# PE's tile loop 40 instructions later in its program, and the queries kept once in DRAM

## The chip, the core and the metric
The kernel runs on one core of a Trainium2 chip. The metric is device microseconds of one execution. All times in this document are microseconds (us) unless marked ns. The core's compute engines are TensorE (PE, with its weight loads listed apart as PEld), VectorE (DVE), ScalarE (ACT) and GpSimd (POOL). SyncE (SP) issues every DMA of this kernel.

## The reference
Two graph layers over N = 4096 nodes with 256 features and a dense 4096 x 4096 adjacency matrix.

```python
def _L0_gnn_ref(node_matrix, adjacency_matrix, Wks, Wqs, Wvs, Wo):
    adj = jnp.maximum(adjacency_matrix, eye)
    q = jnp.einsum('nd,hdk->hnk', node_matrix, Wqs)      # 8 heads of 64
    k = jnp.einsum('nd,hdk->hnk', node_matrix, Wks)
    v = jnp.einsum('nd,hdk->hnk', node_matrix, Wvs)
    scores = jnp.einsum('hqk,hmk->hqm', q, k) * kd ** (-0.5)
    scores = scores + IDENTITY_BIAS * eye - MASK_VAL * (1.0 - adj)
    att = jax.nn.softmax(scores, axis=-1)
    return jnp.einsum('hqm,hmk,hko->qo', att, v, Wo)

def _L1_gnn_ref(h, adj, W_neigh, b_neigh, W_self, b_self):
    adj_norm = adj / (jnp.sum(adj, axis=1, keepdims=True) + 1e-05)
    out = (adj_norm @ h) @ W_neigh.T + b_neigh + h @ W_self.T + b_self
    return jax.nn.relu(out)

x = _layernorm(x + _L0_gnn_ref(x, adj, ...))
x = _layernorm(x + _L1_gnn_ref(x, adj, ...))
```

## The kernel before, in words
Each engine has a program of its own (one block per engine in the source), and the engines meet only at semaphores.

**Prologue.** `x` is transposed on PE (L568) and multiplied by the query, key and value weights. ScalarE evicts the high f16 half of each result (`high_planes`, L832), VectorE the low half (L1022, L1025), both into `stage`, which has two slots used in turn. SyncE then stores the queries from `stage` to a DRAM tensor `q_tiles` (64 DMAs, L299) and the keys from `stage` to `kstack` in on-chip memory (16 DMAs, L321). `q_tiles` holds room for 2 x 64 rows for each tile: the queries are written to the first 64 rows, and two DMAs from DRAM to DRAM (L311) copy them to the second 64 rows, since both halves of the partitions need the same queries. SyncE waits for these copies (`q_doubled`), then loads the queries of tile 0 (`load_q`, L305), and only then issues the key stores. ScalarE may begin its seventh pass of eight (the third of the keys) when the stores of the first pair of keys have landed (`pair_out`, value 576). The values are projected last (L603).

**First layer.** The rows are cut into T = 32 tiles of 128, and each tile has 8 heads. One slot of the schedule is one head of one tile. In it PE does, in this order: 8 transposes of probabilities (`turn`, L637), 8 score matmuls of the head two slots ahead (L619), 4 transposes, 8 value matmuls (L648), 16 value matmuls on blocks that a DMA transposed (`cross_values`, L665), 4 score matmuls, 8 and 16 value matmuls, 4 score matmuls, 8 value matmuls and 8 more on another DMA-transposed part (`half_values`, L657). The first slot of a tile also has `turn_att` of the tile before (L674), the second slot its output projection (`project`, L682). DVE adds the mask to the scores (L1062) and makes low halves (L1074), ACT does the exponentials (L855), high halves (L874) and planes (L862, L869) and evicts the low part of the result once a slot (L880), POOL makes planes (L505, L511, L517) and, in slots 4 to 6 of each tile, the mask of the next tile (L491). SyncE issues five DMA transposes a slot (L341, L345, L351), four 512 KB pieces of the next adjacency rows a tile, and `load_q` for each half of the heads of the next tile (`next_q`, in slots 3 and 7). PE's tile 0 is written out, tiles 1 to 30 are a hardware loop (`pe.Fori(1, T - 1)`), and tile 31 is written out again. Thus the loop runs 30 times and its branch is taken 29 times.

**Second layer.** 32 tiles again, of adjacency transposes (L777) and aggregation matmuls (L788). PE has a second hardware loop there.

**PE's program as a list of instructions.** The compiled program of PE before the change has 6,859 instructions of 64 bytes, numbered here from 0. The body of the tile loop is 2,494 to 4,098 (1,605 instructions, of which 1,488 are matmuls and weight loads and the rest register arithmetic and the branch, which is number 4,098). The first 21 of them, to 2,514, are the 8 transposes with their 8 weight loads and 5 register instructions. Number 2,515 is the weight load of the first score matmul. The second loop's body is 6,395 to 6,649. These numbers are a count over the compiled list, not a view of the profile.

Of the kernel before, what the change touches and what calls it, by code (L numbers as in the profile page):

```python
# [5 lines left out]
P = 128  # L6
# [12 lines left out]
F16 = mybir.dt.float16  # L19


def gnn_two_layers(nc, x, adj, Wks, Wqs, Wvs, Wo, W_neigh, b_neigh, W_self, b_self, out):
# [12 lines left out]

    N, D = x.shape
    H, _, KD = Wks.shape
    T = N // P
    DC = D // P
# [4 lines left out]
    HH = H // 2  # L44
# [14 lines left out]
    scratch = nc.dram_tensor("x_plus_attention", [N, D], F32, kind="Internal").ap()  # L59


    q_tiles = nc.dram_tensor("q_tiles", [T, 2, 2 * KD, 2, HH, P], F16, kind="Internal").ap()

    with ExitStack() as ctx:
        def sb(name, shape, dt):
            return ctx.enter_context(nc.sbuf_tensor(name, shape, dt))

        def sem(name):
            return ctx.enter_context(nc.semaphore(name))
# [10 lines left out]
        q_sb = sb("q_sb", [P, 2, 2, HH, P], F16)  # L80
# [106 lines left out]
        def later(g, n):  # L187

            return not isinstance(g, int) or g >= n
# [9 lines left out]
        const_ready, const_step = sem("const_ready"), sem("const_step")  # L199
# [1 line left out]
        xT_filled, xT_emptied = sem("xT_filled"), sem("xT_emptied")  # L201
        kv_filled, kv_hi, kv_lo = sem("kv_filled"), sem("kv_hi"), sem("kv_lo")
        pair_out = [sem(f"pair_out_{i}") for i in range(2)]
        q_doubled, q_loaded = sem("q_doubled"), [sem(f"q_loaded_{i}") for i in range(2)]

        scores_ready, masked_ready, neg_max_ready = (
            sem("scores_ready"), sem("masked_ready"), sem("neg_max_ready"))
# [44 lines left out]
        OUT_COUNT = (0, 256, 512, 576, 640)  # L252
# [11 lines left out]
        def _(sp):  # L264
# [29 lines left out]
            for j in range(PAIRS):  # L294
                sp.wait_ge(kv_lo, (j + 1) * NS)
                tiles = slice(j * T // 4, (j + 1) * T // 4)
                for h in range(H):
                    for s in range(2):
                        sp.dma_start(q_tiles[tiles, h // HH, 0:KD, s, h % HH, :].rearrange("t k n -> k t n"),  # L299
                                     stage[(h % 2) * KD:(h % 2 + 1) * KD, j % 2, s,  # L300
                                           (h // 2) * CHUNK:(h // 2 + 1) * CHUNK].rearrange(
                                               "k (t n) -> k t n", n=P)).then_inc(pair_out[j % 2], 16)

            def load_q(t, part):
                sp.dma_start(q_sb[:, part].rearrange("p s h n -> p (s h n)"),  # L305
                             q_tiles[t, part].rearrange("k s h n -> k (s h n)")).then_inc(q_loaded[part], 16)

            for i in range(2):
                sp.wait_ge(pair_out[i], OUT_COUNT[2])
            for part in range(2):  # L310
                sp.dma_start(q_tiles[:, part, KD:2 * KD].rearrange("t k s h n -> t (k s h n)"),  # L311
                             q_tiles[:, part, 0:KD].rearrange("t k s h n -> t (k s h n)")).then_inc(q_doubled, 16)
            sp.wait_ge(q_doubled, 32)
            for part in range(2):
                load_q(0, part)

            for j in range(PAIRS):
                for s, ready in enumerate((kv_hi, kv_lo)):
                    sp.wait_ge(ready, (PAIRS + j + 1) * NS)
                    for e in range(2):  # L320
                        sp.dma_start(kstack[s * KD:(s + 1) * KD, 2 * j + e, :],  # L321
                                     stage[e * KD:(e + 1) * KD, j % 2, s, :]).then_inc(pair_out[j % 2], 16)

            sp.wait_ge(kv_filled, 2 * PAIRS * NS + T)
            for half in range(2):
# [37 lines left out]
            def next_q(t, part):  # L363
                wait_apart(sp, scores_ready, (t * H + (part + 1) * HH) * NC)
                load_q(t + 1, part)
# [188 lines left out]

        @block.tensor
        def _(pe):
            pe.wait_ge(const_ready, 1)

            QT = T // 4

# [33 lines left out]
            n = PAIRS * NS  # L594
# [16 lines left out]

            def scores(g, h, t, c):
                if c == 0 and h % HH == 0:
                    pe.wait_ge(q_loaded[h // HH], 16 * (t + 1))
                if later(g, 1) or c >= 2:
                    pe.wait_ge(masked_ready, g * NC + c - 1)
                for part in range(2):
                    for b in range(CHUNK // SUB):
                        mm = pe.matmul(score_ps[c % 2][:, b, :], q_sb[:, h // HH, part, h % HH, :],  # L619
                                       kstack[:, h, c * CHUNK + b * SUB:c * CHUNK + (b + 1) * SUB],  # L620
                                       start=(part == 0), stop=(part == 1), skip_group_check=True)
                mm.then_inc(scores_ready, 1)
# [391 lines left out]
        def _(dve):  # L1014
# [82 lines left out]

            def slot(t, h):
                g, _, _ = head(t, h, 0)
                g1, h1, _ = head(t, h, 1)  # L1100
                g2, h2, t2 = head(t, h, 2)
# [186 lines left out]
```

## Time and profile before

| what | us |
|---|---|
| median of 3 runs | 3149.95 (3124.57, 3149.95, 3151.66) |
| the profiled execution's own time | 3156.8 |
| its span, first to last instruction | 3155.1 |
| PE busy in the span | 2869.7 (91%) |
| ACT busy | 2290.8 (73%) |
| DVE busy | 2112.0 (67%) |
| POOL busy | 1845.4 (58%) |

The mean granted TensorE clock was 0.952 of full speed. Times in rows count from the start of the span. A view of waits names, for each group of instructions, what ended the idle time before it. "issue" there is idle time for which the profile shows no other engine or DMA as the cause. A view of an engine's timeline gives start, length, line, operation and count, and in brackets the idle time before it.

### The profile page before, as it was taken

What the parts mean: (1) busy time and instruction counts of PE and PEld (TensorE: products, weight loads), DVE (VectorE), ACT (ScalarE), POOL (GpSimd) and SP (SyncE); (2) the same over time, 40 slices, a digit from 0 to 9 for tenths busy, and PEclk for the clock granted to TensorE, in tenths of its full rate; (3) what the DMA queues carried; (4) which work ended last, traced back from release to release, by engine and by line L of the source; (5) the groups of instructions that cost most, each with busy time, mean ns of one, the idle gap of its engine ahead of it and who ended that gap; (6) DMA issues with size and microseconds to landing.
All of it is one profiled execution on the core that took longest, in us unless ns stands there. A gap on an engine that the chain in (4) does not pass through costs nothing.

```text
span 3155.1 us, 84187 instructions
## 1 busy us (share of the span) xinstructions
PE 2869.7 (91%) x26632; PEld 2043.8 (65%) x26632; DVE 2112.0 (67%) x4551; ACT 2290.8 (73%) x3970; POOL 1845.4 (58%) x1350
## 2 busy tenths in 40 slices
PE   8799888998899999988899998898889988989999
PEld 4347666666667766666666666666666666755555
DVE  3267676777777777776777777776767776755555
ACT  3258777777777777777788777777777777855664
POOL 0027676777777777767667777766767776720000
PEclk9899999999999999999999999999999999999999
DMA  7939999999999999999999999999999999973764
GB/s 191 236 66 181 159 164 163 169 165 169 167 168 165 166 170 172 171 170 165 164 171 170 168 169 165 166 168 163 166 165 168 169 169 166 161 206 148 268 244 171
DMA packets 1453863, 542.75 MB, mean 172 GB/s; under 512 B 1397872, under 2 KB 1423728, under 8 KB 1448304
## 3 DMA queue, kind: packets, MB, share of 16 engines
q1 hardware_dynamic: 1453552, 537.85, 89.5%
q8 instruction: 287, 4.70, 0.6%
q14 instruction: 24, 0.20, 0.0%
HBM read 176.95 MB, written 25.17 MB: 64 GB/s over the span
## 4 chain that ended last, share of the span: by engine, by line
PE 56%; SPq 16%; issue 11%; DMA 9%; POOL 5%; ACT 2%; DVE 0%; POOLq 0%; ACTq 0%; DVEq 0%
PE banks L619 17%; PE banks L665 8%; DMA crossT<-prob 7%; PE banks L788 7%; PE banks L637 7%; PE banks L648 6%; SPq L341 5%; SPq L345 5%; POOL prob L511 3%; PE banks L574 2%; SPq L351 2%; PE banks L657 2%; PE banks L777 2%; PE banks L682 2%; ACT prob L855 2%
## 5 line engine op out<-in xcount | busy, mean ns | idle before, releaser
L1062 DVE CUSTOM_DVE_ANT_0 prob<-banks,addmask 128x1024 f32<-128x1024 f32 x1024 | 1249.0, 1220 | 582.0 <-PE banks L619 407.1
L511 POOL TENSOR_TENSOR prob<-prob,flank 128x1024 f16<-128x1024 f32 x512 | 1087.9, 2138 | 164.6 <-ACT flank L862 136.1
L855 ACT ACTIVATE prob<-prob,neg_max 128x1024 f32<-128x1024 f32 x1024 | 1166.0, 1141 | 7.2 <-DVE neg_max L1069 7.2
L619 PE MATMUL banks<-kstack,q_sb 128*128 128x512 f16 x4096 | 1072.4, 397 | 63.3 <-issue 60.3
L619 PEld LDWEIGHTS banks<-kstack,q_sb 128*128 128x128 f16 x4096 | 392.1, 101 | 417.8 <-issue 126.4
L665 PE MATMUL banks<-vstack,crossT 128*128 128x128 f16 x8192 | 554.3, 222 | 85.0 <-DMA crossT<-prob 84.8
L874 ACT ACTIVATE probT<-banks 128x512 f16<-128x512 f32 x768 | 451.7, 588 | 226.6 <-PE banks L637 208.2
L505 POOL CAST flank<-prob 128x1024 f16<-128x1024 f32 x256 | 265.3, 1036 | 593.2 <-ACT prob L855 569.8
L1074 DVE TENSOR_TENSOR probT<-banks,probT 128x512 f16<-128x512 f32 x768 | 523.9, 682 | 112.3 <-ACT probT L874 103.5
L665 PEld LDWEIGHTS banks<-vstack,crossT 128*128 128x128 f16 x8192 | 488.0, 99 | 96.2 <-DMA crossT<-prob 95.6
L637 PE MATMUL banks<-ident,prob 128*128 128x128 f32 x3072 | 451.8, 283 | 95.1 <-issue 88.5
L648 PEld LDWEIGHTS banks<-vstack,probT 128*128 128x128 f16 x6144 | 419.4, 100 | 131.4 <-issue 8.8
L648 PE MATMUL banks<-vstack,probT 128*128 128x128 f16 x6144 | 480.3, 222 | 1.8 <-DVE probT L1074 1.8
L637 PEld LDWEIGHTS banks<-ident,prob 128*128 128x128 f32 x3072 | 362.1, 145 | 169.5 <-issue 106.3
L862 ACT ACTIVATE flank<-prob 128x1024 f16<-128x1024 f32 x256 | 270.4, 1056 | 187.8 <-DMA crossT<-prob 186.5
L517 POOL TENSOR_TENSOR prob<-prob 128x512 f16<-128x512 f32 x256 | 296.7, 1159 | 137.1 <-ACT prob L869 136.6
L788 PE MATMUL banks<-vstack 128*128 128x512 f16 x1024 | 241.2, 379 | 0.0
L855 ACT ACTIVATION_READ_ACCUMULATOR prob<-prob,neg_max 128x1 f32 x1024 | 197.0, 192 | 0.0
L880 ACT ACTIVATE row_low<-banks,inv_sum 128x64 f32<-128x64 f32 x256 | 78.6, 307 | 120.6 <-PE banks L657 118.9
L869 ACT ACTIVATE prob<-prob 128x512 f16<-128x512 f32 x256 | 158.3, 618 | 0.0
L657 PE MATMUL banks<-vstack,halfT 128*128 128x128 f16 x2048 | 158.1, 221 | 0.0
L788 PEld LDWEIGHTS banks<-vstack 128*128 128x128 f16 x1024 | 95.0, 98 | 91.6
(88 smaller groups left out, 1862.2 us busy)
## 6 DMA issues: line engine op xcount, KB each, us to landing
flank<-in_adj_dram SPq DMA_DIRECT2D x128, 512.0 KB, 4.5
addmask<-in_adj_dram SPq DMA_DIRECT2D x16, 2048.0 KB, 7.7
flank<-in_adj_dram SPq DMA_DIRECT2D x16, 2048.0 KB, 9.3
q_sb<-q_tiles SPq DMA_DIRECT2D x64, 256.0 KB, 3.1
q_tiles<-vstack SPq DMA_DIRECT2D x64, 128.0 KB, 2.5
kstack<-vstack SPq DMA_DIRECT2D x16, 512.0 KB, 8.9
crossT<-flank SPq DMA_TRANSPOSE x512, 3.5
crossT<-prob SPq DMA_TRANSPOSE x512, 3.4
```

The costliest lines, as they stand in the source:

```text
L511: pool.tensor_tensor(low_plane(h, i), prob[:, h % 2, first:first + CHUNK], high_plane[:, i, :], ALU.subtract).then_inc(plane_low_ready[i], 1)
L517: pool.tensor_tensor(planes[:, 1, :], prob[:, h % 2, HALF * SUB:(HALF + 1) * SUB], planes[:, 0, :], ALU.subtract).then_inc(half_low_ready, 1)
L619: mm = pe.matmul(score_ps[c % 2][:, b, :], q_sb[:, h // HH, part, h % HH, :], kstack[:, h, c * CHUNK + b * SUB:c * CHUNK + (b + 1) * SUB], ...
L637: mm = pe.transpose(bank_of(k)[:, b * P:(b + 1) * P], prob[:, h % 2, m * P:(m + 1) * P], ident[:, :])
L648: mm = pe.matmul(av_ps, probT[:, k, b, part, :], vstack[:, h, TURNED[k] * BS + b, :], start=(k == 0 and b == 0 and part == 0), stop=False)
L665: mm = pe.matmul(av_ps, crossT[:, i, part, b, :], vstack[:, h, CROSS[i] * CB + b, :], start=False, stop=False)
L788: mm = pe.matmul(banks[:, 4 + i, :], adjT[i][:, m * P:(m + 1) * P], gsplit[:, m].rearrange("p s d -> p (s d)"), start=(m == 0), stop=(m == ...
L855: act.activation(cols, cols, ACT.Exp, bias=neg_max[:, h % 2:h % 2 + 1], accum_out=chunk_sum[:, h % 2, c:c + 1]).then_inc(exp_ready, 1)
L862: act.activation(high_plane[:, 0, :], prob[:, h % 2, 2 * CHUNK:3 * CHUNK], ACT.Copy).then_inc(plane_high_ready[0], 1)
L874: act.activation(probT[:, k, :, 0, :], bank_of(k).rearrange("p (b q) -> p b q", b=BS), ACT.Copy).then_inc(hi_ready, 1)
L1062: dve.tensor_tensor_reduce(prob[:, h % 2, cols], score_ps[c % 2].rearrange("p b n -> p (b n)"), addmask[:, cols], 1.0, LOWEST, ALU.add, AL ...
L1074: dve.tensor_tensor(probT[:, k, :, 1, :], bank_of(k).rearrange("p (b q) -> p b q", b=BS), probT[:, k, :, 0, :], ALU.subtract).then_inc(lo_ ...
```

## The change
PE executes 81 waits for `const_ready` at its start in place of one. These take 40 more instructions in its program, so everything after them, the tile loop included, lies 40 instructions later. The queries are stored once in `q_tiles`, which loses its second 64 rows, and `load_q` loads the same rows twice, onto partitions 0 to 63 and 64 to 127, with one DMA each. The two copies from DRAM to DRAM and the wait for them are gone. The load of tile 0's queries now stands behind the stores of the keys. PE's wait for the queries counts 32 for each load in place of 16.

```diff
-    q_tiles = nc.dram_tensor("q_tiles", [T, 2, 2 * KD, 2, HH, P], F16, kind="Internal").ap()
+    q_tiles = nc.dram_tensor("q_tiles", [T, 2, KD, 2, HH, P], F16, kind="Internal").ap()
...
-        q_doubled, q_loaded = sem("q_doubled"), [sem(f"q_loaded_{i}") for i in range(2)]
+        q_loaded = [sem(f"q_loaded_{i}") for i in range(2)]
...
-                        sp.dma_start(q_tiles[tiles, h // HH, 0:KD, s, h % HH, :].rearrange("t k n -> k t n"),
+                        sp.dma_start(q_tiles[tiles, h // HH, :, s, h % HH, :].rearrange("t k n -> k t n"),
...
             def load_q(t, part):
-                sp.dma_start(q_sb[:, part].rearrange("p s h n -> p (s h n)"),
-                             q_tiles[t, part].rearrange("k s h n -> k (s h n)")).then_inc(q_loaded[part], 16)
-
-            for i in range(2):
-                sp.wait_ge(pair_out[i], OUT_COUNT[2])
-            for part in range(2):
-                sp.dma_start(q_tiles[:, part, KD:2 * KD].rearrange("t k s h n -> t (k s h n)"),
-                             q_tiles[:, part, 0:KD].rearrange("t k s h n -> t (k s h n)")).then_inc(q_doubled, 16)
-            sp.wait_ge(q_doubled, 32)
-            for part in range(2):
-                load_q(0, part)
+
+                for e in range(2):
+                    sp.dma_start(q_sb[e * KD:(e + 1) * KD, part].rearrange("p s h n -> p (s h n)"),
+                                 q_tiles[t, part].rearrange("k s h n -> k (s h n)")).then_inc(q_loaded[part], 16)
 
             for j in range(PAIRS):
                 for s, ready in enumerate((kv_hi, kv_lo)):
...
                         sp.dma_start(kstack[s * KD:(s + 1) * KD, 2 * j + e, :],
                                      stage[e * KD:(e + 1) * KD, j % 2, s, :]).then_inc(pair_out[j % 2], 16)
+
+            for part in range(2):
+                for i in range(2):
+                    sp.wait_ge(pair_out[i], OUT_COUNT[2])
+                load_q(0, part)
...
-            pe.wait_ge(const_ready, 1)
+
+
+            for _ in range(81):
+                pe.wait_ge(const_ready, 1)
...
-                    pe.wait_ge(q_loaded[h // HH], 16 * (t + 1))
+                    pe.wait_ge(q_loaded[h // HH], 32 * (t + 1))
```

## Rows read from the trace of the kernel before

**Rows 1.** The chain that ended last, shares of the span

```profile
PE 56%; SPq 16%; issue 11%; DMA 9%; POOL 5%; ACT 2%; DVE 0%; POOLq 0%; ACTq 0%; DVEq 0%
```

**Rows 2.** Waits by engine, 330 to 2730 us: waiter, cause, us in total, times, longest

```profile
PE banks L637 <- issue: 88.5, 29, 3.7
...
PE banks L665 <- DMA crossT<-prob: 79.0, 54, 4.1
...
PE banks L619 <- issue: 60.3, 29, 2.7
```

**Rows 3.** PE's timeline where the loop's branch is taken the first time

```profile
369.86 1.09 PE L637 MATMUL banks<-ident,prob 128*128 128x128 f32 x8 [3.09 <-issue]
373.38 3.59 PE L619 MATMUL banks<-kstack,q_sb 128*128 128x512 f16 x8 [2.43 <-issue]
376.76 1.06 PE L637 MATMUL banks<-ident,prob 128*128 128x128 f32 x4
...
379.53 1.03 PE L619 MATMUL banks<-kstack,q_sb 128*128 128x512 f16 x4
```

**Rows 4.** PE's timeline where tile 31, written out behind the loop, begins

```profile
2725.27 1.04 PE L637 MATMUL banks<-ident,prob 128*128 128x128 f32 x8
2726.15 1.89 PE L619 MATMUL banks<-kstack,q_sb 128*128 128x512 f16 x8
2727.87 0.60 PE L637 MATMUL banks<-ident,prob 128*128 128x128 f32 x4
...
2729.65 1.03 PE L619 MATMUL banks<-kstack,q_sb 128*128 128x512 f16 x4
...
2734.06 1.04 PE L637 MATMUL banks<-ident,prob 128*128 128x128 f32 x8
```

**Rows 5.** Window behind the branch: length, PE, PEld, DVE, ACT, POOL busy, PEclk, DMA share, GB/s

```profile
373.40:376.70 3.30, 3.30 (x8) 1.24 (x9) 1.07 (x1) 0.48 (x2) 2.29 (x2) 0.50 0.74 221
```

**Rows 6.** DMA queues over the whole span: packets, MB, share of 16 engines

```profile
q8 instruction: 287, 4.70, 0.6%
```

**Rows 7.** DMA queues from 449 to 532 us, one round of the loop

```profile
q8 instruction: 9, 0.15, 0.7%
```

**Rows 8.** DMA queues, 2940 to 3100 us, in the second loop: the only row

```profile
q1 hardware_dynamic: 5274, 41.32, 69.9%
```

**Rows 9.** Windows of tiles 1 and 0, columns as in rows 5

```profile
287.60:366.50 78.90, 72.81 (x751) 55.45 (x749) 58.33 (x125) 63.65 (x115) 57.67 (x43) 0.96 1.03 172
...
215.90:287.60 71.70, 67.67 (x733) 51.30 (x733) 56.48 (x117) 62.48 (x114) 59.23 (x43) 1.00 1.05 177
```

**Rows 10.** The chain in order of time, round two: PE's output projection

```profile
472.96 1.78 PE banks L682 x8
```

**Rows 11.** SyncE's timeline in the prologue: start, length, line

```profile
87.49 1.30 SPq L311 DMA_DIRECT2D q_tiles<-q_tiles  x2
115.71 0.82 SPq L305 DMA_DIRECT2D q_sb<-q_tiles  x2
116.57 36.81 SPq L321 DMA_DIRECT2D kstack<-vstack  x16
```

**Rows 12.** ACT's timeline in the prologue

```profile
99.82 0.60 ACT L832 ACTIVATE vstack<-banks 128x512 f16<-128x512 f32 x1 [1.12 <-PE banks L574]
129.02 4.03 ACT L832 ACTIVATE vstack<-banks 128x512 f16<-128x512 f32 x8 [28.60 <-DMA kstack<-vstack]
```

**Rows 13.** PE's timeline in the prologue

```profile
130.39 17.00 PE L574 MATMUL banks<-prob,wreg 128*128 128x512 f32 x32 [16.88 <-DVE vstack L1025]
147.22 13.90 PE L603 MATMUL banks<-wreg,prob 128*128 128x512 f32 x32
```

**Rows 14.** The tile q_sb: its loads, ns min/median/max, first and last start

```profile
L305 SPq DMA_DIRECT2D q_sb<-q_tiles x64: 332/337/530, 115.7 to 2729.5; - x64
```

**Rows 15.** The first work of PE

```profile
6.91 3.52 PE L568 MATMUL banks<-ident,vstack 128*128 128x128 f32 x16 [6.91 <-DMA vstack<-in_x_dram]
```

**Rows 16.** SyncE's timeline inside the loop's first round

```profile
289.78 2.33 SPq L351 DMA_TRANSPOSE halfT<-prob  x1
```

## The prediction, made before the changed kernel ran
> **What bounds the kernel now.** I read the page first: PE is busy 91% of the span and the chain that ended last is mostly PE, with 11% "issue" [rows 1]. Issue is time for which no engine is to blame, so I asked for the waits of the tile loop. PE has two of them that occur exactly 29 times each: 88.5 us ahead of L637 and 60.3 us ahead of L619 [rows 2]. The loop's branch is taken 29 times, so both belong to it. The timeline of one such place shows the order: PE stops 3.09 us at the loop's first instruction, does 8 transposes, stops 2.43 us again before the first score matmul, and then runs at half speed for a while: the 8 score matmuls reach from 373.38 to 376.76 (3.38 us) and the next group from 376.76 to 379.53 (2.77 us) [rows 3]. Where tile 31 begins without a branch, the same groups take 1.72 us (2726.15 to 2727.87) and 1.78 us (2727.87 to 2729.65), with no stop, and the whole first slot takes 8.79 us (2725.27 to 2734.06) [rows 4]. The clock granted over the slow stretch was 0.50, the lower level (1.2 of 2.4 GHz), after the two stops [rows 5]. One branch so costs 88.5 / 29 = 3.05, plus 60.3 / 29 = 2.08, plus (3.38 - 1.72) + (2.77 - 1.78) = 2.65: 7.8 us of PE's time, and 29 of them 226 us.
>
> **Where the two stops come from.** The DMA queues hold instruction fetches: 287 packets, 4.70 MB, 16.4 KB each, so 256 instructions of 64 bytes [rows 6]. One round of the loop has 9 of them [rows 7], and the second layer's loop has none [rows 8]. So a loop can keep its instructions, and this one doesn't. The second stop lies between instructions 2,514 and 2,515, at the same place every round; I take it for a border between two blocks of 256. Borders then lie at 2,515, 2,771 and so on to 4,051: seven inside the body 2,494 to 4,098, hence eight blocks, and with the block fetched ahead beyond the end nine, which is the nine of the row. The first pass through 27 blocks without the first two adds some 26, and 26 + 29 x 9 = 287 also agrees with the page [rows 6]. At the branch PE first waits for the block with the loop's start, executes its 21 instructions, and waits again for the next block. The second loop (6,395 to 6,649) has one border inside (6,611), so two blocks and one ahead, and these three stay in place [rows 8].
>
> **The shift by 40.** Seen from the code, borders move 40 instructions ahead: 2,475, 2,731, ... 4,011, 4,267. The border that stood 21 instructions into the body now lies before it. Six are left inside, so the loop has seven blocks, and eight with the one ahead. My forecast is that eight are held where nine are not: oldest out first, nine blocks in a store for eight miss every time, eight never. The rows bound the store only from 3 (the second loop) to 8 (nine blocks missed), so this is the step with the least behind it; a store is likely made for a power of two, which leaves 4 and 8, and I choose 8 since the longest programs are PE's. The second loop keeps one border inside (6,571) and changes nothing.
>
> The Trainium skill, page "Runtime: NRT & Kernel Launch", section "Instruction fetch mechanics", gives 16 KiB blocks and 2,048 instructions for PE's store, which would be eight blocks; the trace agrees on the block size (16.4 KB) and no run here shows the store's size. The same section also says the store is only two lines and that a taken branch out of this two-page window forces a fetch. By that rule the loop would miss after the change as well, as in the first rival below. The trace does not agree with it: by that rule the second loop's three blocks should miss too, and there is no fetch in it [rows 8].
>
> **What of the 226 us is gained.** A stop of PE is also time in which the others catch up, so I look at tiles that began without one. The mean tile of the loop from 366.5 to 2725.27 us is 81.3 us. Taking the entry slot at its unstopped 8.79 us in place of about 16.8 (7.8 to 8.1 less) gives 73.4. Tile 0 took 71.7 us [rows 9], without the projection of a tile before (1.78 us on PE [rows 10]), so 73.5 with it; but tile 1, the only loop tile entered without a branch, took 78.9 at a DMA share of 1.03 [rows 9]. PE's waits for DMA transposes already take 79.0 us in 54 places [rows 2]; with PE earlier there will be more. Lower bound 73.4, upper 78.9; I take 75.5, close to the mean of the three (75.3). So 81.3 - 75.5 = 5.8 us x 29 = 168 us; between 70 and 229.
>
> **The queries.** SyncE issues the two copies at 87.49 and is held until 115.71, and only then stores keys, from 116.57 [rows 11]. ACT has finished its sixth pass at 100.4 and waits 28.60 us for the first pair's stores until 129.02 [rows 12], 12.5 us after their issue. PE stands 16.88 us for it, and its next 32 matmuls take 17.00 us where 32 of the same shape take 13.90 just after [rows 13]: 20.0 us in all. Without the copies the first pair's stores go out when its pass is done, about 86.7 (eight evictions 1.72 apart before the sixth pass), and land at 86.7 + 12.5 = 99.2, before ACT wants them at 101.5. The next pair's go out at 101 and land by 113.5, ACT wanting them at 115. So the whole 20 us goes; at worst half, if the stores land later behind the query stores. The later load of tile 0's queries is hidden by the value projections. What is late next is the last key stores: ACT waits for them before it evicts values, by the same 12.5 us, and PE covers that with eight banks of work (the 32 matmuls of 13.90 us).
>
> **Costs added.** SyncE issues 64 more loads, 0.34 us each [rows 14], 21.6 us of its own time, nearly all of it beside PE's work. It is in order, and behind a load stand DMA transposes, so some comes through: SyncE has 16% of the chain [rows 1]. Bounds 0 and 22 us, taken 3. The 40 instructions at the start lie beside PE's wait for its first input until 6.91 us [rows 15] and would have to take 0.17 us each to show: 0; without that cover up to 7 us, once. Bytes loaded stay the same, and 8 MB of copies vanish.
>
> **Sum.** 3156.8 (profiled) - 168 - 20 + 3 = 2972. The profiled run was 7 us above the median of the runs, so 2965 against 3149.95. Own range: 3150 - 229 - 20 = 2901 to 3150 - 70 - 10 + 10 = 3080.
>
> **Rivals.**
> *A smaller store.* The loop still fetches every block, eight a round. For: the rows only say at least 3. Against: nothing but the choice above. It would still gain: the block beyond the end is asked for 87 instead of 47 instructions before the branch, about 1 us earlier at PE's pace, and behind the branch 237 instructions lie before the next border instead of 21, so the second stop (2.08 us) goes. About 3.1 us x 29 = 90: 3150 - 90 - 17 = 3043.
> *The gain is absorbed.* The tile is set by the circle of DMA transposes, POOL and ACT, and PE's stops only fill its slack. For: tile 1 at 78.9 us, SyncE's 16%. Against: the slots after the entry run at PE's own pace. The loop gives 0 to 20: about 3125. The same time comes if the border isn't where I put it and the change doesn't move the loop off a block.
> *SyncE's queue sets the pace, slower.* A DMA issue usually takes 0.34 us here but a transpose's can take 2.33 when the queues are full [rows 16]. If each of the 62 extra loads inside the tiles took that, with transposes behind it on the path, that is 62 x 2.33 = 144 us; with the prologue's 20 off and no loop gain 3274. It decides from the point where SyncE has no slack left in slots 3 and 7; it turns the sum positive only if the loop gives less than 124 us. Against: existing loads never took over 0.53 [rows 14].
>
> **Numbers.** Forecast 0.78, smaller store 0.11, absorbed 0.08, queue 0.03. A change under about 1% can't be told from none here. Faster by over 1% (below 3118): 0.78 + 0.11 + a little of the absorbed case = 0.91; within 1% 0.06; slower 0.03. Range for 8 in 10: 2895 to 3075, which holds the smaller store too.
>
> **What would show it.** Right: instruction fetches fall from 287 to about 26; the issue waits ahead of L637 and L619 vanish; the first slot of each tile takes about 8.8 us; no half speed behind it; more waits of PE and ACT for crossT; ACT's 28.60 us wait gone and the first scores 20 us earlier. Wrong: eight fetches a round and one stop left (smaller store), stops gone but tiles still near 81 us (absorbed), or SyncE's chain share up and waits for DMA after slots 3 and 7 (queue).

## The result, and the profile after

| | before | after |
|---|---|---|
| median, us | 3149.17 (4 runs, 3124.57 to 3151.66) | 2830.6 (4 runs, 2826.19 to 2834.94) |
| ratio, 95% interval | | 0.8991 (0.8938 to 0.9044) |
| profiled execution, its span | 3156.8, 3155.1 | 2833.68, 2831.9 |
| mean granted clock of it | 0.952 | 0.996 |

The kernel is 318.6 us faster. I had forecast 2965, a gain of 185, and my range ended at 2895. The direction and the mechanism held, the size didn't.

The fetches come first, from the DMA queues over the whole span (packets, MB, share). 287 have become 27; I had said about 26 [rows 6].

```profile
q8 instruction: 27, 0.44, 0.1%
```

The chain that ended last in the kernel after, shares of the span. "issue" has gone from 11% to 7% [rows 1]. The shares of SPq (16% to 19%) and POOL (5% to 6%) have risen.

```profile
PE 57%; SPq 19%; issue 7%; DMA 7%; POOL 6%; ACT 3%; POOLq 0%; DVE 0%; ACTq 0%; DVEq 0%
```

PE's timeline where the loop's branch is taken the first time, the place that answers to [rows 3]. Neither stop is there. The 8 score matmuls reach from 352.87 to 354.59 (1.72 us, was 3.38), which is full speed, and the slot from 351.99 to 360.77 is 8.78 us long.

```profile
351.54 0.61 PE L658 MATMUL banks<-vstack,halfT 128*128 128x128 f16 x8
351.99 1.04 PE L638 MATMUL banks<-ident,prob 128*128 128x128 f32 x8
352.87 1.89 PE L620 MATMUL banks<-kstack,q_sb 128*128 128x512 f16 x8
354.59 0.60 PE L638 MATMUL banks<-ident,prob 128*128 128x128 f32 x4
...
360.77 0.50 PE L638 MATMUL banks<-ident,prob 128*128 128x128 f32 x3
```

The waits from 310 to 2450 us of the kernel after: waiter, cause, us in total, times, longest. No wait of PE's L638 or L620 for "issue" is listed any more. I had expected more waits for the transposed blocks with PE earlier. PE's have more than halved instead, from 79.0 us in 54 places [rows 2] to 34.0 in 36. This line is the first sign that more was won than the stops. For the others it is mixed: ScalarE's waits for the same transposes went from 169.2 us in 94 places to 138.3 in 120, GpSimd's from 17.4 in 17 to 54.5 in 47.

```profile
PE banks L666 <- DMA crossT<-prob: 34.0, 36, 4.2
```

Windows of one tile of the kernel after, the first for tile 2, the second for one in mid-loop (columns as in [rows 5]). My lower bound for a tile was 73.4 us. Tile 2 is below it already.

```profile
351.90:424.20 72.30, 70.16 (x752) 53.68 (x750) 58.33 (x125) 63.05 (x113) 57.58 (x42) 1.00 0.97 187
...
1000.00:1070.60 70.60, 69.60 (x751) 53.80 (x750) 57.95 (x127) 63.62 (x115) 57.66 (x43) 1.00 0.97 191
```

From here on I use a table worked out from PE's timelines: the mean length of each slot over tiles 2 to 30, between the ends of the `half_values` groups that close the slots. Slot 0 is the one behind the branch.

```
us               slot 0    1      2     3     4     5      6     7    tile
before            16.86  10.13   8.34  8.34  8.35  8.96  11.86  8.50  81.33
after              8.79  10.22   8.34  8.34  8.36  8.40   9.57  8.64  70.65
shift alone (e1)   8.79  10.13   8.34  8.34  8.35  8.34   9.44  8.64  70.37
```

A tile is 10.68 us shorter: 8.07 in slot 0, and 0.56 + 2.29 = 2.85 in slots 5 and 6, with slots 1 and 7 giving back 0.23. Times 29 that is 310 us. Tile 1, entered without a branch, takes 78.97 us against 78.90 before: it was never like the others. A slot's mean comes from one profiled execution of each kernel; the changed kernel in a second one (e15 below) gives 70.63 for the tile.

In the prologue, the SyncE timeline of the kernel after. The stores of the keys start at 88.10 instead of 116.57 and the queries are loaded behind them, four loads for two [rows 11].

```profile
88.10 46.53 SPq L314 DMA_DIRECT2D kstack<-vstack  x16
134.76 4.66 SPq L307 DMA_DIRECT2D q_sb<-q_tiles  x4
```

PE's timeline of the same stretch. The 16.88 us wait [rows 13] is gone. The first score matmuls start at 185.60; they started at 204.40 before, so the prologue gives 18.8 us.

```profile
79.56 49.09 PE L575 MATMUL banks<-prob,wreg 128*128 128x512 f32 x114
128.48 13.90 PE L604 MATMUL banks<-wreg,prob 128*128 128x512 f32 x32
...
185.60 1.90 PE L620 MATMUL banks<-kstack,q_sb 128*128 128x512 f16 x8 [1.42 <-DVE vstack L1030]
```

The loads of the tile q_sb: 128 issues at a median of 532 ns, where 64 took 337 [rows 14].

```profile
L307 SPq DMA_DIRECT2D q_sb<-q_tiles x128: 478/532/1879, 134.8 to 2405.0; - x128
```

### The profile page after: what moved, and what is told of

Its sections match the earlier page's. It is cut to its first block, busy times and chain, and to the rows that moved or that the text cites. A ratio compares the mean times of both kernels' runs of the same rounds, so it can differ in the third digit from the quotient of the medians.

```text
span 2831.9 us, 84348 instructions
## 1 busy us (share of the span) xinstructions
PE 2755.3 (97%) x26632; PEld 1992.6 (70%) x26632; DVE 2103.6 (74%) x4551; ACT 2288.3 (81%) x3970; POOL 1844.4 (65%) x1350
## 3 DMA queue, kind: packets, MB, share of 16 engines
q1 hardware_dynamic: 1454416, 529.47, 88.7%
## 4 chain that ended last, share of the span: by engine, by line
PE 57%; SPq 19%; issue 7%; DMA 7%; POOL 6%; ACT 3%; POOLq 0%; DVE 0%; ACTq 0%; DVEq 0%
PE banks L620 16%; PE banks L666 8%; PE banks L789 8%; SPq L343 7%; PE banks L638 6%; SPq L339 6%; PE banks L649 6%; DMA crossT<-prob 4%; POOL prob L509 4%; PE banks L575 4%; SPq L349 2%; ACT prob L856 2%; PE banks L778 2%; PE banks L658 2%; DMA flank<-in_adj_dram 2%
## 5 line engine op out<-in xcount | busy, mean ns | idle before, releaser
L620 PE MATMUL banks<-kstack,q_sb 128*128 128x512 f16 x4096 | 1012.0, 380 | 3.0 <-DVE vstack L1030 1.4
L620 PEld LDWEIGHTS banks<-kstack,q_sb 128*128 128x128 f16 x4096 | 382.0, 98 | 317.4 <-DVE chunk_max L1063 4.5
L666 PE MATMUL banks<-vstack,crossT 128*128 128x128 f16 x8192 | 543.2, 219 | 42.0 <-DMA crossT<-prob 41.3
L666 PEld LDWEIGHTS banks<-vstack,crossT 128*128 128x128 f16 x8192 | 478.2, 98 | 50.6 <-DMA crossT<-prob 50.4
L649 PEld LDWEIGHTS banks<-vstack,probT 128*128 128x128 f16 x6144 | 407.9, 98 | 125.7 <-DVE wreg L1090 2.0
L649 PE MATMUL banks<-vstack,probT 128*128 128x128 f16 x6144 | 469.0, 219 | 1.6 <-DVE probT L1075 1.6
L638 PE MATMUL banks<-ident,prob 128*128 128x128 f32 x3072 | 430.7, 274 | 5.9 <-ACT prob L856 2.5
L638 PEld LDWEIGHTS banks<-ident,prob 128*128 128x128 f32 x3072 | 346.0, 140 | 67.2 <-ACT prob L856 17.3
```

The lines of the kernel that those rows point to most:

```text
L638: mm = pe.transpose(bank_of(k)[:, b * P:(b + 1) * P], prob[:, h % 2, m * P:(m + 1) * P], ident[:, :])
L649: mm = pe.matmul(av_ps, probT[:, k, b, part, :], vstack[:, h, TURNED[k] * BS + b, :], start=(k == 0 and b == 0 and part == 0), stop=False)
L666: mm = pe.matmul(av_ps, crossT[:, i, part, b, :], vstack[:, h, CROSS[i] * CB + b, :], start=False, stop=False)
```

## The experiments

### One half of the change at a time
The first takes the kernel before and only lengthens PE's program; the second takes the kernel after and only removes that.

```diff
e1_shift_only (from the kernel before)
-            pe.wait_ge(const_ready, 1)
+            for _ in range(81):
+                pe.wait_ge(const_ready, 1)

e2_queries_only (from the kernel after)
-            for _ in range(81):
+            for _ in range(1):
```

> The kernel before with only the 81 waits (40 instructions), queries stored, doubled and loaded as before. Instruction fetches fall to 27 as after the whole change, and the first slot of a tile takes 8.79 us. Theory A (the entry stop itself also caused part of the delay in slots 5 and 6 of the tile before the change): mean tile 70.7 us as after the change, time 2831 + 20 (prologue) = 2851. Theory B (the new form of the query loads removed that delay): mean tile 73.4 us, the old tile less 8 us, time 2851 + 30 x 2.7 = 2932.

> The changed kernel with one wait in place of 81, so the tile loop lies where it was. 287 fetches minus none. Theory A: mean tile 81.3 us, as before, time 3149 - 20 = 3129. Theory B: mean tile 81.3 - 2.7 = 78.6, time 3129 - 81 = 3048.

Measured: e1 2841.4 us, ratio 0.8999 (0.8982 to 0.9016), 27 fetches. e2 3149.74 us, ratio 0.9979 (0.9957 to 1.0002), 287 fetches. The shift is nearly the whole of the gain, and the tile of 70.37 us in e1 rules out that the new loads shortened slots 5 and 6 (theory B, 73.4). e2 came out 21 us above the 3129 I had expected. In e1, ACT's timeline still has the wait for the key stores, so the prologue's part belongs to the queries:

```profile
130.66 4.03 ACT L833 ACTIVATE vstack<-banks 128x512 f16<-128x512 f32 x8 [28.80 <-DMA kstack<-vstack]
```

In e2 the prologue gains 18.6 us (the first slot ends at 205.8, was 224.4) and the loop hands much of it back: a tile of the profiled execution takes 82.11 instead of 81.33. Beside the shift the same loads cost 70.65 - 70.37 = 0.28 us a tile. I had put them at 3 us in all; they are 0.28 x 30 = 8 beside the shift. In the loop that fetches, the profile says 0.78 x 29 = 23, but e2's profiled execution (3160.95 us) was 11 us slower than its median. By the ratio of all its executions e2 gained 7 us (14 to none), which leaves some 12 (5 to 19) for the loads.

### Where the border is, and how many blocks are held
In the kernel after, only the number of waits differs. Two waits make one instruction, so 41 of them are a shift of 20 instructions, 45 of 22, 411 of 205 and 425 of 212.

```diff
-            for _ in range(81):
+            for _ in range(41):     # e3_shift_20
+            for _ in range(45):     # e4_shift_22
+            for _ in range(411):    # e5_shift_205
+            for _ in range(425):    # e6_shift_212
```

> The changed kernel with 41 waits: a shift of 20 instead of 40, which leaves the block border one or two instructions inside the loop's body. Theory (border 21 to 22 instructions behind the loop's start before the change, store of eight blocks): nine blocks a round are fetched as before, 287 in all, the two stops of an entry lie back to back, and the time is that of the queries alone, 3129, give or take 20. If the border lies elsewhere: 2831 as after the change.

> The changed kernel with 45 waits: a shift of 22, two instructions more than in the run with 20. Theory: the border now lies at or just ahead of the loop's first instruction, 27 fetches in all and 2831, as with 40. If gain grows gradually with the shift rather than at a border: about halfway, 2980.

> The changed kernel with 411 waits, a shift of 205. By the border found between 20 and 22, the loop then begins 183 instructions into its first block and its branch stands 4 instructions ahead of the eighth block. Theory (eight blocks held, counted by where the branch stands): 27 or 28 fetches, tiles of 70.7 us, and 2831 plus up to 10 us for the longer start. If PE reads far enough ahead of the branch to enter the next block: 9 fetches a round again and about 3130.

> The changed kernel with 425 waits, a shift of 212: the branch stands 3 instructions behind the border, so the loop touches eight blocks again and nine with the one ahead. Theory: 9 fetches a round, some 288 in all, a stop at the entry and a second one 66 instructions behind it that is shorter than 2.08 us since more work lies before it; tiles near 80 us and about 3110 plus up to 10. If what counted was only that the loop begins at or behind a border: 2831 to 2841.

| shift | us, ratio | fetches | mean tile |
|---|---|---|---|
| 20 | 3177.38, 1.0058 (1.0037 to 1.008) | 287 | 82.88 |
| 22 | 2836.1, 0.8976 (0.8957 to 0.8996) | 26 | 70.93 |
| 205 | 2836.34, 0.9002 (0.8972 to 0.9033) | 27 | 70.62 |
| 212 | 2890.2, 0.9173 (0.9133 to 0.9213) | 63 | 72.02 |

Two instructions, 20 against 22, are worth 341 us. The border is where I had read it from the second stop, and filler as such brings nothing. With the shift of 20 it lies one or two instructions into the body, and the two stops fall together ahead of L638. Together they cost more than apart: e3 is 28 us slower than e2 and outside my 3129 give or take 20, with 17.82 us in slot 0 against 16.99. These are the DMA queue and the wait (330 to 2400 us) of e3:

```profile
q8 instruction: 287, 4.70, 0.6%
```

```profile
PE banks L638 <- issue: 159.6, 25, 7.1
```

At the other end, a shift of 212 brings a new border in front of the branch's end, so that the loop touches eight blocks of its own again, with a ninth ahead. I had expected all nine to miss in every round, at 3110 us. The queue and the waits of e6:

```profile
q8 instruction: 63, 1.03, 0.1%
```

```profile
PE banks L638 <- issue: 16.7, 4, 4.4
```

63 is 27 + 4 x 9, and there are 4 waits. So 25 rounds miss nothing and 4 rounds (at the entries of tiles 8, 20, 23 and 25) fetch all nine. Eight touched blocks are therefore held. My reading of the rest: the ninth matters only in a round in which it is asked for before the branch leaves, which in e6, with the border 3 instructions ahead, is a close race, and in the kernel before, 47 ahead, was the case in every round. No row shows the request itself. The two executions of e6, 2883.17 and 2897.23 us, lie 14 us apart, where one such round costs 80.2 - 70.7 = 9.5 us. The forecast "eight held, nine not" stands, with that condition added as the likely one.

In e5 the 205 instructions are no longer covered: PE's first work starts at 23.92 us in place of 6.87, and the first slot ends 16 us later. The kernel takes only 6 us longer (two executions), for tiles 0 and 1 are 8.9 us shorter than in the kernel after. Why is open.

The Trainium skill, page "Runtime: NRT & Kernel Launch", section "Instruction fetch mechanics", gives PE 2,048 instructions, eight blocks. By that rule these runs come out as they did. Its other rule, a store of two lines that every far branch misses, would leave the changed kernel with fetches in each round; no round of e4 or e5 has one.

### What the 2.85 us in slots 5 and 6 are
Slots 5 and 6 lie some 50 us behind the branch, on instructions ahead of which no wait for "issue" stands in either kernel. Three theories (A here is narrower than in e1's expectation). F: the instruction fetches themselves, nine a round, hold up the DMA transposes that these slots wait for. A: the time lost at the entry shifts PE against the other engines, and slots 5 and 6 show it late. G: as A, but it takes an idle PE, not just a late one. A and G are tried in a loop without fetches, by delaying PE at the entry by about what the stops cost: e7 with repeated transposes (they compute the same again), e10 with waits that are met already.

```diff
e7_busy_entry (in turn)
+                for _ in range(19 if k == 0 and h == 0 and not isinstance(t, int) else 1):
                     for b in range(BS):

e10_idle_entry (ahead of the slot)
+                if h == 0 and not isinstance(t, int):
+                    for _ in range(150):
+                        pe.wait_ge(const_ready, 1)
```

> The changed kernel in which, in the loop, the first four transposes of each tile are done 19 times over (72 more transposes of 0.109 us, 7.9 us a tile, same result); the loop still has seven blocks, so no fetch and no stop. Theory A (lost time at the tile's entry, of whatever kind, brings back the delay in slots 5 and 6): entry slot 16.7, slots 5 and 6 back at 9.0 and 11.9, tile 81.3 us, time 2831 + 30 x 10.6 = 3149. Theory F (the instruction fetches themselves, 16 KB through one DMA engine each, held up the transposes in slots 5 and 6): these stay at 8.4 and 9.6, tile 78.5 us, time 2831 + 30 x 7.9 = 3068.

> The changed kernel with 150 more waits for const_ready (75 instructions of 0.106 us, 8.0 us of PE's sequencer, of which some 2 us lie beside queued work) at the start of the loop's body, which still has seven blocks: PE stands idle at each entry, but nothing is fetched. Theory F (the fetches held up the transposes of slots 5 and 6): entry slot 15 to 17 us, slots 5 and 6 at 8.4 and 9.6 as after the change, tile 77 to 79. Theory G (an idle stop of PE, with its slower clock, brings the delay back, which busy work did not): slots 5 and 6 at 9.0 and 11.9, tile 80 to 81.5.

| | slot 0 | slot 5 | slot 6 | tile | us | ratio |
|---|---|---|---|---|---|---|
| e7 busy | 16.65 | 8.34 | 9.23 | 78.02 | 3046.58 | 0.9672 (0.9647 to 0.9697) |
| e10 idle | 18.41 | 8.34 | 9.28 | 79.83 | 3101.13 | 0.9848 (0.9812 to 0.9883) |

Both have 27 fetches. With as large a loss at the entry (larger in e10), slots 5 and 6 are shorter than in the kernel after, not longer: A and G fall. PE's timeline at an entry of e10, and then at one of e7, also shows the clock by itself:

```profile
349.67 0.61 PE L658 MATMUL banks<-vstack,halfT 128*128 128x128 f16 x8
357.63 1.96 PE L638 MATMUL banks<-ident,prob 128*128 128x128 f32 x8 [7.35 <-issue]
359.39 3.35 PE L620 MATMUL banks<-kstack,q_sb 128*128 128x512 f16 x8
```

```profile
352.26 8.90 PE L639 MATMUL banks<-ident,prob 128*128 128x128 f32 x80
361.00 1.89 PE L620 MATMUL banks<-kstack,q_sb 128*128 128x512 f16 x8
```

After 7.35 us of idleness the transposes take 1.96 us for 1.04 and the score matmuls 3.35 for 1.89, although nothing is fetched. In e7, after 8.90 us of transposes, they take 1.89. e7's mean clock is 0.998, e10's 0.959. So the slow stretch of [rows 3] belongs to the standstill, not to the fetches.

For F, ACT issues copies that nobody reads from inside the tile loop of the kernel after. Eight a tile of 16 KB each, a fetch's size: e11 from DRAM to DRAM in a form that is split into many packets, e12 from a single partition of kstack to DRAM, so that each stays in one piece. e13 has e12's copies only in slots 0 to 3. The cuts leave out SyncE's wait for the copies, behind the loops.

```diff
e11_act_dma (in ACT's slot; extra is a new DRAM tensor)
+                if not isinstance(t, int):
+                    act.dma_start(extra[bass.ds(t, 1), h, :], x[0:16, :].rearrange("(a n) d -> a (n d)", a=1)
+                                 ).then_inc(extra_done, 16)

e12_row_copies
+                if not isinstance(t, int):
+                    act.dma_start(extra[bass.ds(t, 1), h, :], kstack[0:1, 0:2, :].rearrange("p h n -> p (h n)")
+                                 ).then_inc(extra_done, 16)

e13_row_copies_early
+                if not isinstance(t, int) and h in (0, 1, 2, 3):
```

> The changed kernel with eight copies of 16 KB from DRAM to DRAM a tile, one at the start of each slot, issued by ScalarE; nothing reads them. Theory F: without any stop of PE, slots 5 and 6 grow towards 9.0 and 11.9 (at least 1 us of the 2.6 together), the tile by as much, time 2860 to 2920. Theory G: no change beyond ScalarE's issue time, slots 5 and 6 at 8.4 and 9.6, time 2831 to 2845.

> The changed kernel with eight copies of 16 KB a tile, one at the start of each slot, issued by ScalarE, now from one partition's row of kstack to one row in DRAM, so that each lies on one DMA engine. Theory F (a long transfer on one engine holds up the transposes, which need all of them): slots 5 and 6 grow by at least 1 us together towards 9.0 and 11.9, tile 71.7 to 73.3, time 2860 to 2910, more if the copies take longer than a fetch's 1 us. If single-engine transfers don't matter either: tile 71.0 as with the spread copies, 2844, and the cause stays open.

> The same with copies in slots 0 to 3 of ScalarE's schedule only. Theory F with the slack as its condition (slots 0 to 4 have slack between transposes and PE's use of them, 5 and 6 have none since POOL writes masks there): tile within 0.3 us of 70.65, time 2831 to 2842. If transfers hurt wherever they fall: half of what e12 loses.

| | slot 1 | 3 | 4 | 5 | 6 | tile | us | ratio |
|---|---|---|---|---|---|---|---|---|
| after | 10.22 | 8.34 | 8.36 | 8.40 | 9.57 | 70.65 | 2830.6 | 0.8991 |
| e11 | 10.21 | 8.34 | 8.37 | 8.50 | 9.81 | 71.01 | 2844.17 | 0.9028 (0.8993 to 0.9063) |
| e12 | 11.15 | 8.61 | 8.59 | 9.86 | 10.42 | 74.40 | 2935.09 | 0.9309 (0.9283 to 0.9334) |
| e13 | 11.13 | 8.67 | 8.60 | 8.56 | 9.88 | 72.61 | 2876.45 | 0.9123 (0.9097 to 0.9148) |

The queues of ACT's copies, e11 first, then e12 (packets, MB, share). The same bytes travel as 7680 packets and as 480. That is 32 a copy (16 of 1 KB and 16 of 4 bytes) and 2 a copy (one of 16 KB and one of 4 bytes):

```profile
q10 hardware_dynamic: 7680, 3.95, 0.6%
```

```profile
q10 hardware_dynamic: 480, 3.93, 0.6%
```

The waits of PE in e12, then in e13 (330 to 2400 us):

```profile
PE banks L670 <- DMA crossT<-prob: 98.1, 132, 4.3
```

```profile
PE banks L670 <- DMA crossT<-prob: 55.6, 74, 3.1
```

Spread, eight copies cost 0.36 us a tile; in one piece they cost 3.75, and 2.31 of it in slots 5 and 6. F as I had put it for e11 (at least 1 us in slots 5 and 6, 2860 us or more) is so refuted; what is left of it holds for long packets only, and there the cost was larger than my 2860 to 2910. My reading is that a long packet stands ahead of the small ones on one DMA engine, and that a transpose is done when its last part is; no row shows that. The copies of e11 and e12 also read from different memories, DRAM and kstack, and no run separates this from the packets' length. The queues of the kernel before from 420.6 to 440.8 us, slots 5 and 6 of tile 2, show that two fetches fall into them:

```profile
q8 instruction: 2, 0.03, 0.7%
```

But two fall into slots 1 and 2 of the same tile as well (384.3 to 402.4 us), and those slots aren't longer. F so stands by three things: A and G are refuted, e6 has the delay within one kernel (its four rounds with fetches take 9.55 to 10.05 us in slot 5 and 10.8 to 11.1 in slot 6, the others 8.40 and 9.67), and e12 makes it without a fetch. It isn't closed: the profile doesn't name the DMA engine of a fetch, and e13 missed. I had expected copies in slots 0 to 3 to cost 0.3 us at most, since only slots 5 and 6 have no slack. They cost 1.96 us, most of it in slots 1, 3 and 4, which fetches never lengthened. Why fetches spare those slots stays open.

### Where the prologue's 19 us were
e8 and e14 are e1 with SyncE's order changed. In e8 the copies are issued first, but SyncE stores the keys before it waits for them. In e14 the copies stand behind the key stores too.

```diff
e8_keys_first
             (the two copies)
-            sp.wait_ge(q_doubled, 32)
-            for part in range(2):
-                load_q(0, part)
             for j in range(PAIRS):
                 ... (the key stores)
+            sp.wait_ge(q_doubled, 32)
+            for part in range(2):
+                load_q(0, part)

e14_copies_last: the two copies (sp.dma_start(q_tiles[:, part, KD:2 * KD]...)) moved down with them
```

> The kernel before with the 81 waits and one thing moved: the stores of the keys stand ahead of the wait for the two copies, the copies stay and the queries are loaded with one DMA. If SyncE's standing still was what held ACT for 28.80 us: that wait shrinks to under 5 us, PE's 17 us go, and the time is 2841 - 20 = 2821, the best so far. If it was the copies' own traffic that held up the key stores: ACT still waits over 10 us and the time is above 2831.

> The shift alone, with the two copies and the load of tile 0's queries moved behind the key stores: queries still doubled in DRAM and loaded with one DMA. If the copies' traffic ahead of the key stores was the whole of ACT's wait: it goes as in the changed kernel, the first slot ends near 206 us, tiles take 70.3 as with the old loads, and the time is 2831 - 10 = 2821, below the changed kernel. If the copies then hold up the start of the tiles (27 us of landing from about 135): first slot ends later than 206 and the time is 2831 or more.

e8: 2832.09 us, ratio 0.8992 (0.8968 to 0.9015); the first slot ends at 220.8, against 225.7 in e1 and 205.5 in the kernel after. SyncE's timeline shows the stores issued at 88, and ACT's that they still land late:

```profile
86.90 1.30 SPq L311 DMA_DIRECT2D q_tiles<-q_tiles  x2
88.24 60.04 SPq L317 DMA_DIRECT2D kstack<-vstack  x16
```

```profile
125.15 4.03 ACT L833 ACTIVATE vstack<-banks 128x512 f16<-128x512 f32 x8 [24.75 <-DMA kstack<-vstack]
```

So 24.75 of the 28.80 us remain with SyncE free. It was not mainly SyncE's standing still that held the keys, as my working had it, but the copies ahead of them in the queue. e14: 2815.64 us, ratio 0.8926 (0.8904 to 0.8949); the first slot ends at 206.1. The copies now run behind the keys (SyncE's timeline) and nothing waits for them:

```profile
88.92 46.37 SPq L314 DMA_DIRECT2D kstack<-vstack  x16
135.32 3.55 SPq L318 DMA_DIRECT2D q_tiles<-q_tiles  x2
166.62 0.82 SPq L305 DMA_DIRECT2D q_sb<-q_tiles  x2
```

This keeps the whole gain of the prologue and the 64 loads of before. Both kernels once more, side by side on one chip:

> The changed kernel itself, unaltered, beside the next one on the same chip: 2831, ratio 0.899.

> The kernel of the run before last (shift of 40, queries doubled in DRAM behind the key stores, one DMA for each load of queries). If its tiles of 70.2 against 70.65 us are what sets it below the changed kernel: 2817, 12 to 15 us below the run beside it. If the difference was the chip's: within 5 us of it.

The changed kernel: 2830.83 us (2828.15 to 2831.72, 5 runs), 0.8971 (0.8958 to 0.8984). With the copies last: 2815.35 us (2813.07 to 2819.21, 5 runs), 0.8924 (0.8911 to 0.8938). The second is 15.5 us faster. By the profiles of this pair its tiles 2 to 30 are 0.30 us shorter (70.33 against 70.63), 9 us in all, and tile 1 is 2.2 us shorter; e14 against the kernel after gave 0.42. All four profiles with the old loads beside the shift (e1, e8, e14, e16) have tiles of 70.23 to 70.37, all four with the new ones (after, e4, e5, e15) of 70.62 to 70.93.

### One load for both halves
e9 (with the shift of 22) replaces the two loads of each half of the heads by one that reads the same rows twice.

```diff
-                for e in range(2):
-                    sp.dma_start(q_sb[e * KD:(e + 1) * KD, part]..., q_tiles[t, part]...).then_inc(q_loaded[part], 16)
+                sp.dma_start(q_sb[:, part].rearrange("p s h n -> p (s h n)"),
+                             rows.rearrange("(a k) f -> a k f", a=1).broadcast_to([2, KD, 2 * HH * P])
+                             ).then_inc(q_loaded[part], 16)
```

> The changed kernel with a shift of 22 instead of 40 and one DMA for each load of queries, whose source rows are repeated for both halves of the partitions. If the second DMA of each load costs SyncE's queue the 0.28 us a tile by which the tiles of the whole change (70.65) lie above those of the shift alone (70.37): tile 70.4, time 2822. If it is the bytes or the rows' form: no change, 2831.

3075.65 us, ratio 0.9764 (0.9729 to 0.98), a miss. It has 26 fetches and slot 0 at 8.79, but tiles of 78.81 us: slot 1 takes 15.26 and slot 5 11.35. The loads stand in slots 3 and 7 of SyncE's schedule, go out in PE's slots 4 and 0, and the cost comes in the slot behind. PE's wait and the loads of e9:

```profile
PE banks L667 <- DMA crossT<-prob: 180.3, 101, 4.2
```

```profile
L307 SPq DMA_DIRECT2D q_sb<-q_tiles x64: 565/602/1726, 133.3 to 2645.8; - x64
```

Issuing is no dearer (602 ns against 2 x 532), so by elimination it is the transfer that stands in the way of the transposes. The Trainium skill, page "DMA: Bandwidth & Descriptors", section "Why a DMA increments its semaphore by 16 and not by 1", spreads a transfer over the largest number of DMA engines up to 16 that divides the slowest dimension of its source and that of its target; here these are 2 and 128, which gives 2 engines. The packets fit that: the SyncE queue has 1,452,496 of them in e9 and 1,454,416 in e4, which differs only in the loads. The 1,920 that are missing are all of 4 bytes, and are 64 x 30: two such packets at the end of a load where two loads had 16 each. It would be the same thing as in e12, a few engines held long. No row names the engines or shows a transpose held behind such a load, so that last step is argued and not shown.

## Why the prediction was right and wrong
**Blocks and border, right.** The border read off the second stop holds to within two instructions (e3, e4), the store holds eight blocks (e4, e5, e6), and fetches fell to 27 for a forecast of 26. The smaller store is refuted. My count of the first pass was loose: 27 blocks without two are 25, and 26 was what 287 - 29 x 9 asked for. What I hadn't seen is that the ninth block doesn't always count (e6); a power of two as the reason for eight was a guess that came out.

**The stops and the clock, right.** Slot 0 measured 8.79 where I said 8.8. Its loss was 8.07 us, mine 7.8.

**What of the 226 us is gained: the step that failed.** I took 75.5 us for a tile and called 73.4 a lower bound; it measured 70.65. The error is (75.5 - 70.65) x 29 = 141 us, and the forecast was 134 too high. The term assumed that the other engines' slack would keep part of what PE lost at its stops. A tile became shorter by more than that loss instead, 10.68 us for 8.07. Two things went wrong in that one term. First, the bound took away from a tile only what PE lost where it stopped. With the fetches gone slots 5 and 6 are shorter too, by 2.85 us, 83 in all, and that could be seen in the slots of the kernel before: slot 5 at 8.96 and slot 6 at 11.86 among neighbours of 8.34. That the fetches lengthened them is the theory that is left, not a closed case. I read windows of whole tiles and never set the slots beside each other. Second, I drew the value up from 73.4 to 75.5 on account of tile 1, (75.5 - 73.4) x 29 = 61 us. Tile 1 was slow in both kernels (78.90, 78.97), and tile 2 of the kernel after took 72.3: the first tiles are a start-up and say nothing of the loop. That the two agree to 0.1 us is chance: tile 1 took 74.2 in e5, 74.6 in e1 and 79.5 in e4, above the loop's mean in each. That tile 0 with its projection also gave 73.5 was chance. What makes the first tiles slow was not tried.

**More waits for the transposes, wrong for PE.** PE's halved, where I had expected more of them to eat the gain. ScalarE's became more numerous but shorter in sum, and only GpSimd's grew, from 17.4 to 54.5 us.

**The prologue, right in size, wrong in part of its reason.** 18.9 us for 20 forecast. But the copies ahead of the keys held them, not SyncE's wait (e8, e14).

**The loads, mis-sized.** 8 us for 3. I had priced 64 more issues at 0.34 us each, 21.6 us of SyncE's time; with 128 at a median of 532 ns (64 at 337 before [rows 14]) it is 46.5 us. Whether they cost more in a loop that fetches stays open: the profile of e2 says so, its times hardly. By the times the halves multiply, 0.8999 x 0.9979 = 0.898 against 0.8991 measured.

**The other rivals.** Absorbed: e7 shows how much of a loss at the entry the others absorb. 7.86 us more in slot 0 make a tile 7.37 longer than in the kernel after, so next to nothing. SyncE's queue: the slowest load took 1.88 us, once, where the rival wanted 2.33 each time. SyncE's share of the chain rose from 16% to 19%, but of a shorter span.

**In sum:** tiles -310, prologue -19, of which tile 0 gives back 4 (it ends 14.6 us earlier, its first slot 18.9): -325, against 323.1 between the two profiled executions.

## What to carry to other kernels
Count the instruction fetches in one round of a hardware loop: none means that the body is held, and nine means that moving the program by a few instructions may bring it to none (here 341 us between a shift of 20 and one of 22). When you price a stall that goes, lay the parts of the period side by side and compare them with their like: a cause that stops one engine may delay another part of the period through the DMA engines. Never take the first rounds for the steady state. And put bulk copies behind the small transfers that someone waits for; that kept the prologue's gain without the extra loads, and so beat the change that removed the copies by 15.5 us.

## What the hardware showed that I hadn't expected
- PE holds eight blocks of 256 instructions. Nine in rotation miss all nine, every round (287 fetches against 26 or 27). With eight touched and the last entered only 3 instructions ahead of the branch, 25 rounds fetched nothing and 4 fetched nine (e6).
- Copies of 16 KB in one piece from kstack, 8 in a tile of 70 us, at 0.6% of the DMA engines' time, cost 3.75 us a tile (e12); as many bytes from DRAM, in 32 packets a copy, cost 0.36 (e11).
- A wait that is met already isn't free on PE: 75 instructions of them kept it idle for 7.35 us (e10), and 7 more of them at the start moved PE's first work from 23.92 to 24.66 us (e5, e6), about 0.1 us each. Ahead of PE's first input 40 of them are covered, 205 aren't, and inside a loop they aren't.
- PE at half speed after a standstill of 7.35 us, at full speed after 8.90 us spent on transposes (e10, e7).
